# Cross attention and routed experts: GpSimd's scatters with other work between them

## What was changed

The sums of the down weights that were due at steps 58 and 62 are due at 21 and 37 (with the loads and ScalarE's part of each), and each sum that was due at a step `t` with `t % 4 == 3` runs on GpSimd one step later, behind that step's scatter. After the sweep, the last batch group's `norms` and `gaps` stand between the scatters of the remaining batches. Behind the later scatters there is a power of 128x2 elements on a tile that nothing else reads, each waiting for the one before it.

```diff
-SUMS_AT = sorted([*range(TB * 2 + 3, B, TB), B - 6, B - 2])
+SUMS_AT = sorted([*range(TB * 2 + 3, B, TB), TB * 5 + 1, TB * 9 + 1])
+ADDED_AT = [t + 1 if t % TB == TB - 1 else t for t in SUMS_AT]
...
+            def rest(i):
+
+                if i >= 1:
+                    pool.wait_ge(rested, i)
+                pool.tensor_tensor(pause[:, 1, :], pause[:, 0, :], nhalf[:, 0, 0:2], ALU.pow).then_inc(rested, 1)
...
-                if t in SUMS_AT:
-                    down_parts(SUMS_AT.index(t))
-            for n in range(SWEEP - 10, B - TB):
-                scatter_x1(n)
+                if t in ADDED_AT:
+                    down_parts(ADDED_AT.index(t))
+            last = range(SWEEP - 10, B - TB)
+            scatter_x1(last[0])
             norms(NB - 1)
+            scatter_x1(last[1])
             gaps(NB - 1)
             turn_gaps(NB - 1)
+            rests = iter(range(2 * NQ + 2 * TB))
+            for n in last[2:]:
+                scatter_x1(n)
+                rest(next(rests))
             for q in range(2 * NQ):
                 scatter_block(q)
+                if q + 1 < 2 * NQ:
+                    rest(next(rests))
                 if q % 3 == 2 and q // 3 in range(TB):
                     scatter_x1(B - TB + q // 3)
+                    rest(next(rests))
```

More of the change, by code:

```diff
@@ L130, in xattn_moe @@
         base = sb("base", [2 * E], BF16)
-        nhalf = sb("nhalf", [2, TB])
+        nhalf, pause = sb("nhalf", [2, TB]), sb("pause", [2, 2])
         pad, zeros = sb("pad", [ZW]), sb("zeros", [S])
@@ L191, in xattn_moe @@
         mask_loaded = sem("mask_loaded")
-        set_up, ones_set, pad_set, before_ready = sem("set_up"), sem("ones_set"), sem("pad_set"), sem("before_ready")
+        rested, set_up, ones_set, pad_set, before_ready = sem("rested"), sem("set_up"), sem("ones_set"), sem("pad_set"), sem("before_ready")
         st1_done, mv1_ready, early_step, norm_step, xn_ready = map(sem, ("st1_done", "mv1_ready", "early_step", "norm_step", "xn_ready"))
@@ L1290, in _ @@
             pool.memset(nhalf[:], -0.5).then_inc(set_up, 1)
+            pool.memset(pause[:], 1.0).then_inc(set_up, 1)
             pool.memset(avg, 1.0 / D).then_inc(avg_set, 1)
             pool.memset(pad[:], 0.0).then_inc(pad_set, 1)
-            pool.wait_ge(set_up, 1)
+            pool.wait_ge(set_up, 2)
             for i in range(len(early)):
```

## The program it belongs to

```python
x = x + _L0_xattn_ref(_layernorm(x, axis=-1), ctx_2048, mask_BxS2_bk0)
x = x + _L0_ffn_ref(_layernorm(x, axis=-1), G, gate_w, up_w, down_w, lora_A, lora_B)

# cross attention
scores = jnp.einsum('bsd,bmd->bsm', hidden_states, memory_tokens) * scale
scores = jnp.where(memory_mask[:, None, :], scores, neg_inf)
attn = jax.nn.softmax(scores, axis=-1)
readout = jnp.einsum('bsm,bmd->bsd', attn, memory_tokens)
...
# experts
scores = jax.nn.softmax(jnp.einsum('bsh,he->bse', x, G), axis=-1)
value, indices = jax.lax.top_k(scores, TOPK)
...
gate = jax.nn.silu(jnp.einsum('bsh,efh->bsef', x, gate_w))
up = jnp.einsum('bsh,efh->bsef', x, up_w)
gated = gate * up
out = jnp.einsum('bsef,bse,ehf->bsh', gated, w, down_w)
lr = jnp.einsum('bsh,erh->bser', x, lora_A)
out = out + LORA_SCALE * jnp.einsum('bser,bse,ehr->bsh', lr, w, lora_B)
```

## Baseline

| | |
|---|---|
| median of 3 runs | 511.49 us (511.32 to 511.58) |
| profiled execution, its own time | 511.94 us |
| its span | 510.1 us |
| TensorE matmul busy | 490.4 us (96%) |
| VectorE busy | 468.0 us (92%) |
| ScalarE busy | 343.9 us (67%) |
| GpSimd busy | 281.6 us (55%) |
| TensorE's granted clock, mean | 0.996 |
| DMA, mean over the span | 371 GB/s |

### One profiled run, no edit

The page is one execution under the profiler, slowest core; times in us unless marked ns, Lnnn a source line. Parts: engine busy times, 40 slices in busy tenths (PEclk is TensorE's granted clock), DMA queues, the critical chain, the costliest instruction groups (busy, mean ns, idle before and its releaser), DMA issues.

```text
span 510.1 us, 16151 instructions
## 1 busy us (share of the span) xinstructions
PE 490.4 (96%) x4040; PEld 434.2 (85%) x4040; DVE 468.0 (92%) x1883; ACT 343.9 (67%) x927; POOL 281.6 (55%) x381
## 2 busy tenths in 40 slices
PE   7899999999999999899999999999999999999993
PEld 7788888888888787788888999998999999999992
DVE  5799999999999998789999999998999999999995
ACT  4677888878877688777777787876444544444441
POOL 4226667766767568866544444453454544544454
PEclk9999999999999999999999999999999999999998
DMA  8999999999999999999999999968999999999941
GB/s 305 384 291 341 395 409 404 405 407 405 409 406 378 408 341 311 358 355 412 412 413 412 408 403 377 355 263 308 416 415 415 417 416 417 416 416 414 371 171 70
DMA packets 65607, 189.10 MB, mean 371 GB/s; under 512 B 9582, under 2 KB 9710, under 8 KB 65520
## 3 DMA queue, kind: packets, MB, share of 16 engines
q1 hardware_dynamic: 44352, 120.20, 62.2%
q0 software_dynamic: 20800, 67.65, 33.2%
q10 hardware_dynamic: 368, 0.22, 0.1%
HBM read 114.04 MB, written 78.73 MB: 378 GB/s over the span
## 4 chain that ended last, share of the span: by engine, by line
PE 50%; DVE 8%; issue 4%; POOL 2%; ACT 1%; POOLq 0%; DVEq 0%; ACTq 0%
PE bank L519 12%; PE rd L519 12%; PE bank L497 11%; PE rd L535 6%; PE rd L536 5%; PE rd L526 3%; DVE z_shared L1163 1%; DVE ggT_a L1152 1%; DVE ggT_b L1153 1%; DVE t L1136 1%; DVE z_own L1163 1%; PE bank L370 1%; DVE ggT_b L1148 1%; DVE xe L797 1%; POOL x_rows L1271 0%
## 5 line engine op out<-in xcount | busy, mean ns | idle before, releaser
L674 ACT COPY hT<-bank 128x512 f32<-128x512 f32 x140 | 82.0, 586 | 51.1 <-PE bank L497 50.2
L1271 POOL DMA_INDIRECT x_rows<-xe x64 | 64.5, 1008 | 44.4 <-DVE xe L797 26.8
L519 PE MATMUL bank<-wg_sb,hT 128*128 x560 | 80.3, 286 | 0.4 <-ACT hT L674 0.4
L519 PE MATMUL rd<-wg_sb,hT 128*128 x560 | 80.2, 286 | 0.0
L370 PE MATMUL bank<-cc_sb,xnT 128*128 128x136 f32 x512 | 80.1, 286 | 0.0
L519 PEld LDWEIGHTS bank<-wg_sb,hT 128*128 128x128 f32 x560 | 72.6, 190 | 0.6 <-issue 0.6
L519 PEld LDWEIGHTS rd<-wg_sb,hT 128*128 128x128 f32 x560 | 72.6, 190 | 0.1
L535 PE MATMUL rd<-dn_a,ggT_a 128*128 x140 | 67.0, 479 | 2.5 <-DVE ggT_b L1153 1.9
L370 PEld LDWEIGHTS bank<-cc_sb,xnT 128*128 128x128 f32 x512 | 68.3, 191 | 0.3
L1286 POOL DMA_INDIRECT out_x<-z_shared x41 | 39.9, 973 | 42.9 <-DVE z_shared L1163 38.8
L1163 DVE SCALAR_TENSOR_TENSOR z_shared<-rd,z_shared 128x512 f32<-128x512 f32 x77 | 57.6, 748 | 1.9
(11 more groups left out here) (171 smaller groups left out, 1178.8 us busy)
## 6 DMA issues: line engine op xcount, KB each, us to landing
cc_sb<-in_cc SPq DMA_DIRECT2D x64, 532.0 KB, 7.9
z_shared<-z_rows SPq DMA_DIRECT2D x41, 516.0 KB, 18.9
x_sb<-in_x SPq DMA_DIRECT2D x64, 256.0 KB, 6.7
z_own<-z_rows SPq DMA_DIRECT2D x29, 516.0 KB, 18.2
z_shared<-x_rows SPq DMA_DIRECT2D x36, 260.0 KB, 11.4
z_own<-x_rows SPq DMA_DIRECT2D x34, 260.0 KB, 10.2
z_rows<-pad SPq DMA_DIRECT2D x8, 516.0 KB, 6.5
wg_sb<-in_wg SPq DMA_DIRECT2D x8, 288.0 KB, 6.1
```

The lines of the kernel that those rows point to most:

```text
L519: mm = pe.matmul(gu_ps[q % 2][:, 0:GU], hT[:, q % 2, k, :], wg_flat[:, bass.ds(at + k * GU, GU)], start=(k == 0), stop=(k == KD - 1))
L674: act.copy(hT[:, q % 2, :, :], hT_ps[q % 2][:].rearrange("p (k s) -> p k s", k=KD)).then_inc(hT_ready, 1)
L1271: pool.indirect_dma_start(out=x1_rows[:, :], out_offset=rows_at(row, ROW1), in_=row, in_offset=None, bounds_check=ROWS - 1, oob_is_err=Fal ...
```

## Timing with the edit

Change in run time: +3.5%.

The changed kernel takes 529.08 us (528.19 to 531.16, 8 runs), the kernel before 511.27 us beside it. The ratio is 1.0354, with an interval of 1.0336 to 1.0372: 17.8 us slower. The profiled execution has a span of 527.3 us against 510.1.

The account below looks back on a forecast made before the run. TensorE was taken to set the time in the expert stage, with GpSimd's queue part of its delay late in the sweep. The terms -0.6 + 1.15 + 0.3 = +0.85 gave 512.3 us, range 510.0 to 515.2 us.

Parts of the forecast that it names:

- the likeliest case: Whole kernel: slower by over 0.2%, chance 0.46, against 0.29 for within 0.2% and 0.25 for faster by over 0.2%.
- In the sweep the change adds no work: Sweep: the same work in another order, with two sums of 1.28 us each taken out of the last eight steps.
- a gain of 0.6 us: End of the sweep: moving two sums out and bringing the last norms forward gives back 0.3 to 0.8 us, 0.6 taken.
- just fits the pace: Expert stage: scatter plus power, about 1.95 us of GpSimd, fits the blocks' pace of 1.9 to 2.1 us.
- +1.15 us: Kernel's end: with powers between the last three scatters, the last starts no earlier than 507.15, 1.15 us later.
- +0.3 us: Kernel's end: GpSimd, with hardly any slack, may arrive about 0.3 us late at the last scatters.
- The fear that a late GpSimd holds the second pass's reads by 3 us: Second pass, slow side: reads wait for the first pass's scatters and 3 us are lost; no chance of its own given.

## Review

### Why the prediction was wrong

The direction was right (slower was the likeliest case), the size was not: 0.8 us slower was forecast, 17.8 us were measured.

**The main cause: the down weights' sums, put one step later, collide with VectorE.** With the powers taken out the kernel took 526.6 us; with each sum back in its step as well, and all other parts of the change kept, it took 511.3 us, against 511.5 us before. So the moved sums cost 15.3 us, and the rest of the sweep's new order nothing that can be told from zero. The largest part that was isolated is a collision of two engines: GpSimd's sum of 1.28 us now runs when VectorE writes the token numbers, and this write of 128x4 elements lasts until the sum ends, 691 ns in the mean where it took 166. With the write issued a step earlier (and no powers) the sweep from the third group's norm to the last's became 6.5 us shorter, and the median time 4.0 us. The remainder was read from the traces and not isolated: ScalarE waits twice 2.4 us for a sum to free its buffer, TensorE runs dry behind it, and the two groups of batches take 4.6 us more together, of which the clock is 1.1 us where it fell. The last sum ends at 220.0 us, not at 209.9, so that TensorE waits 2.7 us at the hand-over, after which the clock was 0.83 over 10 us in the changed kernel.

**"In the sweep the change adds no work", so only a gain was possible.** This is the step that failed. The amount of work is the same, but the prediction summed GpSimd's time and never asked beside which VectorE instruction the moved sums would run, nor who waits for their end. It took a shift by one scatter, about 1 us, for a neutral reordering, and forecast a gain of 0.6 us where 11.7 us were lost up to the hand-over. VectorE was busy 9.7 of every 10 us in that stretch, so what held it up held up the sweep: a group with a held write took 12.9 us where it had taken 12.2.

**The two sums taken out of the last steps, and the norms brought forward, give back 0.6 us.** The times neither show nor exclude it: the kernel with just these parts is at a ratio of 0.9998 (0.9981 to 1.0015), that is from 1.0 us faster to 0.8 us slower. In its trace the end of the sweep is 1.3 us shorter and the middle, where the two sums now stand, 0.4 us longer.

**A scatter with its power costs 1.95 us, "just fits the pace", and the backlog of the extra scatters is won back before the second pass.** The cost was right to 2% (1.99 us). The backlog of the four extra scatters was won back too, all but 0.4 us of it by the start of the second pass. What failed is the conclusion that the end costs no more than +1.15 us and +0.3 us for a slightly late arrival. The blocks' pace in the second pass is 2.00 us (56 scatters of the kernel before from 381.44 to 493.36 us), so GpSimd can make up nothing there. With fourteen blocks left it starts a scatter 3.1 us behind its block instead of 0.8, in the kernel before too; without powers it is on time again three blocks later, with them it stays late. The last two blocks, 1.5 and 0.9 us apart, add 1.4 us more than before, about the +1.15 of the sum. So the term of +0.3 us should have been about 2.3, and the two terms together 3.7. Why GpSimd is late at that block is open.

With the powers alone four runs took 514.7, 515.4, 522.2 and 522.5 us; the trace of the fastest shows 4.8 us more in the expert stage than before, and why two runs took 7 us more is open. With a multiplication of 0.21 us in each power's place the kernel took 511.7 us. On top of the late sweep the powers added 2.5 us by the medians (529.1 against 526.6 us) and 4.5 us by the traces, from the first expert matmul to the last scatter. So the powers' price is about the same with and without the sums' loss. The profiled execution without powers hides part of it: its sweep ran 1.0 us longer than the changed kernel's, with the clock lowered behind both of ScalarE's waits and not only behind the first. The medians are within the spread of its four runs (525.2 to 529.4 us).

**The fear that a late GpSimd holds the second pass's reads by 3 us.** Nothing near 3 us was seen. In both kernels with powers TensorE waits for blocks to be read early in the second pass (2.8 us of waits with the powers alone, 1.7 us in the changed kernel, weight loads and matmuls counted), but so it does in one of the six without (1.3 us), so that the cause is not shown. With the powers alone TensorE took 1.2 us more from its first expert matmul to its last than before, and 0.5 us more than without powers and with the sums in their step.

### What to carry to other kernels

Before an instruction of GpSimd is moved, look at what VectorE does in that very microsecond: a short add between tiles of SBUF, or a product of two of them, can last until GpSimd's instruction ends (0.17 us became 0.9, 0.16 became 1.7), and on a VectorE busy 97% of the time all of it is lost. A held instruction does not show as a wait but as a longer duration of the same form, so compare mean ns by form in two traces first. And a filler on an engine that looks half idle is free only while the cycle it makes stays clearly under the pace of the loop: a multiplication that makes it 1.4 us (0.99 + 0.02 + 0.21 + 0.16) of 2.00 cost nothing, a power that makes it 1.99 us left no time to make up a single late scatter, and the 2.3 us of it stood at the end. When a backlog stands at the end, follow it back block by block before a cause is named: here the obvious one, the four extra scatters, had been made up fifty blocks earlier.

### What the runs showed of the hardware

- A VectorE add of 128x4 elements between tiles of SBUF, 0.17 us by itself, took up to 1.8 us beside GpSimd's work, and a product of 128x8 elements with two inputs in SBUF 1.70 us in place of 0.16. Both ended within 0.05 us of GpSimd's sum, where their timelines were compared. The longest add (207.03 to 208.85) began 0.5 us before the sum, while a scatter of GpSimd still ran.
- Not all of GpSimd's work does this. Beside a scatter alone the same add took 0.14 to 0.20 us in the kernel before and at most 0.34 in the changed one, and within a power of 128x2 elements 0.16 us (at 236.37, the power from 235.96 to 236.69, in the changed kernel).
- A power on GpSimd is slow and grows slowly with its size: 1 element per partition took 0.58 to 0.62 us, 2 took 0.71 to 0.75, 4 took 1.04, while a multiplication of 2 took 0.21.
- After nearly the same wait of TensorE at the hand-over (2.25 and 2.27 us) the granted clock fell to 0.66 in the next 10 us in one run and stayed at 1.00 in another, and the expert stage after it differed by 3.5 us.
- At the scatter of block 125 of 140 GpSimd stood idle with its block ready and started it 3.1 us behind the block, in the traces of all eight kernels. The profile names no cause.
